# Sparse expert rows scattered to token order, and the low halves of the gate weights made on GpSimd

## The diff under test

The slot table is now made in two parts, first and second choice, so that from each slot both its token and its place in the result (choice times 4,096 plus token) are known. The rows of a sparse item are scattered to their places by two indirect DMAs of GpSimd instead of stored by SP; unused slots go to rows behind. The token gathers are issued five items ahead in GpSimd's program. The additions then read plain loads of SP, one of 256 KB for each tile with both choices, four buffers. The final result is stored in four rounds between the loads, not all behind the last shared item. For the gate weights, ScalarE writes a float32 copy beside the float16 one, GpSimd subtracts, and GpSimd issues the loads of the raw weights.

```diff
-    def low(self, dve, n):
-        dve.wait_ge(self.p_hi, n + 1)
-        for k in range(KD):
-            last = dve.scalar_tensor_tensor(out=self.dst[what][1][:, k, i * 256:(i + 1) * 256],
-                                            in0=self.g.psum[:, n % 6, k * 256:(k + 1) * 256], scalar=self.scale(n, k),
...
+    def high_and_full(self, act, n):
         what, i = self.groups[n]
         act.wait_ge(self.p_t, n + 1)
+        if n >= 4:
+            act.wait_ge(self.p_lo, n - 3)
         for k in range(KD):
+            turned = self.g.psum[:, n % 6, k * 256:(k + 1) * 256]
+            act.activation(self.dst[what][0][:, k, i * 256:(i + 1) * 256], turned, ACT.Copy, scale=self.scale(n, k))
+            last = act.activation(self.full[n % 4][:, k], turned, ACT.Copy, scale=self.scale(n, k))
+        last.then_inc(self.p_full, 1)
+
+    def low(self, pool, n):
+        pool.wait_ge(self.p_full, n + 1)
+        pool.tensor_tensor(self.dst[what][1][:, :, i * 256:(i + 1) * 256], self.full[n % 4],
+                           self.dst[what][0][:, :, i * 256:(i + 1) * 256], ALU.subtract).then_inc(self.p_lo, 1)
...
             def decode():
-                then(dve.tensor_scalar(token_f, rp[:, 0:SLOT_TILES], BATCH * TIME / 2.0, None, ALU.add))
+                by_first, by_second = rp[:, 0:SLOT_TILES], rp[:, SLOT_TILES:2 * SLOT_TILES]
+                then(dve.tensor_copy(place, by_first))
+                then(dve.tensor_tensor(owner, place, by_second, ALU.add))
+                then(dve.scalar_tensor_tensor(out=behind, in0=owner, scalar=0.0, in1=owner, op0=ALU.is_gt, op1=ALU.subtract))
+                then(dve.tensor_scalar(token_f, behind, -1.0, BATCH * TIME / 2.0, ALU.mult, ALU.add))
                 then(dve.tensor_copy(g.tok, token_f))
                 dve.engine_nop().then_inc(tok_ok, 1)
+
+                then(dve.scalar_tensor_tensor(out=behind, in0=owner, scalar=0.0, in1=g.unused, op0=ALU.is_equal, op1=ALU.mult))
+                then(dve.tensor_scalar(place, by_second, 0.0, float(BATCH * TIME), ALU.not_equal, ALU.mult))
+                then(dve.tensor_tensor(place, place, token_f, ALU.add))
+                then(dve.tensor_tensor(place, place, behind, ALU.add))
+                then(dve.tensor_copy(g.place, place))
+                dve.engine_nop().then_inc(pos_ok, 1)
...
             for t in range(per_item * (SHARED - early - 1), TILES):
                 combine(t)
-                if first and groups_done < len(g.gates.groups):
-                    g.gates.low(dve, groups_done)
-                    groups_done += 1
...
-            for t in range(TILES):
-                for k in range(2):
-                    pool.indirect_dma_start(gat[r], None, g.outs, ...)
+            def scatter(n):
+                pool.wait_ge(y_sp, n + 1)
+                for s in range(2):
+                    c = 2 * n + s
+                    pool.indirect_dma_start(g.outs, bass.IndirectOffsetOnAxis(ap=g.place[:, c:c + 1], axis=0),
+                                            yst[n % 2][:, s * D:(s + 1) * D], None).then_inc(y_out[n % 2], 16)
+
+            for n in range(GATHER_AHEAD):
+                gather(n)
+            pool.wait_ge(pos_ok, 1)
+            for n in range(SPARSE):
+                if n + GATHER_AHEAD < SPARSE:
+                    gather(n + GATHER_AHEAD)
+                scatter(n)
+            if first:
+                pool.wait_ge(w_saved, 16 * SAVES)
+                pool.wait_ge(dn_done, 2 * (early + SPARSE))
+                for n in range(4):
+                    g.gates.load(pool, n)
+                for n in range(len(g.gates.groups)):
+                    g.gates.low(pool, n)
+                    if n + 4 < len(g.gates.groups):
+                        g.gates.load(pool, n + 4)
...
+            sp.wait_ge(y_out[0], scatters[0])
+            sp.wait_ge(y_out[1], scatters[1])
+            results = g.outs[0:2 * BATCH * TIME].rearrange("(k t p) d -> p t k d", k=2, p=P)
+            for t in range(TILES):
+                if t >= FETCHES:
+                    sp.wait_ge(added, 2 * (t - FETCHES) + 2)
+                sp.dma_start(gat[t % FETCHES].rearrange("p (k d) -> p k d", k=2), results[:, t]).then_inc(gat_in[t % FETCHES], 16)
+                if final and t % ROUND == FETCHES - 1 and t >= ROUND:
+                    store_result(t // ROUND - 1)
             if final:
+                store_result(TILES // ROUND - 1)
```

More of the change, by code:

```diff
@@ L36 @@
 KEPT = 2
-GATHERS = 8
+FETCHES = 4
+GATHER_AHEAD = 5
 ROUND = 8
@@ L41 @@
 CHUNK = 16
+SAVES = (SPARSE - 3) // 2
 BY_VECTOR = 4
@@ L99, in __init__ @@
             "small_in", "made", "rw_high", "rw_ok", "ident_ok", "shared_in"))
-        self.scaled, self.split_hi, self.split_lo = map(sem, ("scaled", "split_hi", "split_lo"))
+        self.scaled, self.split_hi, self.split_lo, self.token_raw = map(sem, ("scaled", "split_hi", "split_lo", "token_raw"))
     def loads(self, sp):
@@ L135, in constants @@
         pool.iota(g.iota_i[:, c + TILES:c + TILES + P], pattern=[[1, P]], base=0, channel_multiplier=0).then_inc(self.made, 1)
+        pool.iota(g.iota_i[:, c + TILES + P:c + TILES + P + SLOT_TILES], pattern=[[P, SLOT_TILES]],
+                  base=2 * BATCH * TIME - BATCH * TIME // 2, channel_multiplier=1).then_inc(self.made, 1)
         pool.wait_ge(self.made, 4)
@@ L144, in copies @@
         g = self.g
-        dve.wait_ge(self.made, 11)
+        dve.wait_ge(self.made, 12)
         c = NE + SHARED + SPARSE
         dve.tensor_copy(g.iota, g.iota_i[:, 0:c])
-        dve.tensor_copy(g.token, g.iota_i[:, c:c + TILES])
+        dve.tensor_copy(g.ms, g.iota_i[:, c:c + TILES]).then_inc(self.token_raw, 1)
         dve.tensor_copy(g.lanes, g.iota_i[:, c + TILES:c + TILES + P])
+        dve.tensor_copy(g.unused, g.iota_i[:, c + TILES + P:c + TILES + P + SLOT_TILES])
+        dve.wait_ge(self.token_raw, 1)
+        dve.scalar_tensor_tensor(out=g.token, in0=g.ms, scalar=0.0, in1=g.ms, op0=ALU.is_ge, op1=ALU.add)
         dve.tensor_copy(g.ident16, g.ident).then_inc(self.ident_ok, 1)
@@ L217, in __init__ @@
         self.raw_in = [sem(f"gate_raw_in{r}") for r in range(4)]
-        self.p_t, self.p_hi, self.p_lo = sem("gate_transposed"), sem("gate_high"), sem("gate_low")
+        self.p_t, self.p_full, self.p_lo = sem("gate_transposed"), sem("gate_full"), sem("gate_low")
+        self.full = [g.work[:, 4096 + r * 512:4608 + r * 512].rearrange("p (k n) -> p k n", k=KD) for r in range(4)]
     def load(self, sp, n):
@@ L229, in transpose @@
         if n >= 6:
-            pe.wait_ge(self.p_lo, n - 5)
+            pe.wait_ge(self.p_full, n - 5)
         bank = self.g.psum[:, n % 6]
@@ L240, in scale @@
         return WS if self.groups[n][0] == "o" else self.g.nws[:, k:k + 1]
-    def high(self, act, n):
+    def high_and_full(self, act, n):
         what, i = self.groups[n]
         act.wait_ge(self.p_t, n + 1)
+        if n >= 4:
+            act.wait_ge(self.p_lo, n - 3)
         for k in range(KD):
-            last = act.activation(self.dst[what][0][:, k, i * 256:(i + 1) * 256],
-                                  self.g.psum[:, n % 6, k * 256:(k + 1) * 256], ACT.Copy, scale=self.scale(n, k))
-        last.then_inc(self.p_hi, 1)
-    def low(self, dve, n):
-        what, i = self.groups[n]
-        dve.wait_ge(self.p_hi, n + 1)
-        for k in range(KD):
-            last = dve.scalar_tensor_tensor(out=self.dst[what][1][:, k, i * 256:(i + 1) * 256],
-                                            in0=self.g.psum[:, n % 6, k * 256:(k + 1) * 256], scalar=self.scale(n, k),
-                                            in1=self.dst[what][0][:, k, i * 256:(i + 1) * 256],
-                                            op0=ALU.mult, op1=ALU.subtract)
-        last.then_inc(self.p_lo, 1)
+            turned = self.g.psum[:, n % 6, k * 256:(k + 1) * 256]
[3 more added lines that the diff above has]
+    def low(self, pool, n):
+        what, i = self.groups[n]
+        pool.wait_ge(self.p_full, n + 1)
+        pool.tensor_tensor(self.dst[what][1][:, :, i * 256:(i + 1) * 256], self.full[n % 4],
+                           self.dst[what][0][:, :, i * 256:(i + 1) * 256], ALU.subtract).then_inc(self.p_lo, 1)
 def ffn(nc, g, tag, a, out):
@@ L276, in ffn @@
         yst = [g.late[:, 8192 + r * 512:8704 + r * 512] for r in range(2)]
-        gat = [w[:, c:c + D] for c in [*range(0, 1024, D), *range(3072, 4096, D)]]
+        gat = [w[:, c:c + 2 * D] for c in (0, 512, 3072, 3584)]
         spare = [[w, 0, 1024], [g.late, 8192, 9472], [w, 3072, 4096]]
@@ L316, in ffn @@
         (var_ok, std, r_rows, r_t, r_xt, r_hi, r_lo, r_mm, rt, diff_ok, e_ok, member_ok, rank_ok, slots_ok,
-         lanes_ok, tiles_ok, inv_ok, tok_ok, xn_saved, t_done, xt_ok, up_done, tanh_ok, s_ok, hid_ok, h_hi, h_lo, dn_done, y_sh, y_sp,
+         lanes_ok, tiles_ok, inv_ok, tok_ok, pos_ok, xn_saved, t_done, xt_ok, up_done, tanh_ok, s_ok, hid_ok, h_hi, h_lo, dn_done, y_sh, y_sp,
          added) = map(sem, (
```

(63 more changed lines are left out.)

## The program it belongs to

```python
x = x + 0.5 * ffn(layernorm(x))      # 8 x 512 tokens of 256
x = x + attn(layernorm(x))           # gates from W_a, W_v; a scan over time; W_out
x = x + 0.5 * ffn(layernorm(x))

# ffn: a shared expert, and 2 of 8 experts for each token
logits = xf @ router_w.T + experts_bias
rw, sel = top_k(logits, 2);  rw = softmax(rw)
shared_out = (silu(xf @ sw1) * (xf @ sw3)) @ sw2
moe_out[t] = sum_k rw[t, k] * ((silu(xf[t] @ w1[e]) * (xf[t] @ w3[e])) @ w2[e]),  e = sel[t, k]
```

## The kernel as it stood

| | |
|---|---|
| median of 3 runs | 2005.68 us (2005.43 to 2009.68) |
| profiled execution | 2009.04 us, span 2007.3 us |
| busy: PE, DVE, ACT, POOL | 81%, 70%, 42%, 46% of the span |
| gather of result rows (L997), POOL, 128 | mean 981 ns, then 0.30 us to the next |
| gather of token rows (L986), POOL, 156 | mean 947 ns |
| from issue to landing of a gather | 2.8 us (median) |
| subtraction on POOL of 128x1024 float32 (L67) | 2.13 us each |
| shared items beside the additions, second stage | begin at 1941.51 and 1951.47 us on DVE |

### Its profile

How to read it: one execution, slowest core, us unless ns; L and a number is a source line. 1 busy time by engine, 2 the same in 40 slices (tenths; PEclk the granted TensorE clock), 3 DMA queues, 4 the chain that set the end, 5 groups by cost and what they waited for, 6 DMA issues and landing times. The chain is left out here.

```text
span 2007.3 us, 43396 instructions
## 1 busy us (share of the span) xinstructions
PE 1629.2 (81%) x14384; PEld 1271.8 (63%) x14385; DVE 1408.8 (70%) x4222; ACT 842.6 (42%) x1554; POOL 917.3 (46%) x1293
## 2 busy tenths in 40 slices
PE   2573999999994488888888888885277899999983
PEld 2463899999983345555555555553266799999972
DVE  6564454554468479999999999999768445544474
ACT  4553544444433244444444444442252344444430
POOL 1257422222137467777777777775006322222075
PEclk9996999999995799999999999997569999999997
DMA  9500223222235199898989988998070122222135
GB/s 193 196 1 22 64 79 94 94 94 94 89 98 177 51 232 223 230 229 224 223 226 234 226 222 233 223 225 207 11 271 3 48 63 63 63 63 63 45 101 155
DMA packets 214619, 273.67 MB, mean 136 GB/s; under 512 B 78672, under 2 KB 194128, under 8 KB 210128
## 3 DMA queue, kind: packets, MB, share of 16 engines
q1 hardware_dynamic: 200720, 234.65, 43.9%
q0 software_dynamic: 13760, 37.26, 6.8%
HBM read 149.70 MB, written 122.16 MB: 135 GB/s over the span
## 5 line engine op out<-in xcount | busy, mean ns | idle before, releaser
L458 PE MATMUL psum<-work,expert_weights 128*128 128x256 f16 x5280 | 627.4, 277 | 35.6 <-DVE work L872 29.2
L458 PEld LDWEIGHTS psum<-work,expert_weights 128*128 (+1 forms) x5280 | 522.9, 99 | 107.4 <-issue 18.3
L1194 PE MATMUL psum<-gate_weights,work 128*128 128x272 f16 (+1 forms) x3840 | 481.2, 270 | 10.2 <-POOL work L1433 6.9
L1194 PEld LDWEIGHTS psum<-gate_weights,work 128*128 128x128 f16 x3840 | 314.6, 98 | 124.3 <-issue 66.7
L986 POOL DMA_INDIRECT work<-token_rows,tokens_of_slots x156 | 147.7, 947 | 469.1 <-PE psum L383 442.2
L870 DVE SCALAR_TENSOR_TENSOR work<-work,psum 128x512 f32<-128x512 f32 x220 | 150.9, 686 | 290.5 <-ACT work L651 290.3
L473 PE MATMUL psum<-expert_weights,work 128*128 (+1 forms) x2640 | 328.3, 275 | 8.0 <-DVE work L878 8.0
L473 PEld LDWEIGHTS psum<-expert_weights,work 128*128 128x128 f16 x2640 | 255.4, 99 | 38.6 <-issue 7.7
L658 ACT ACTIVATE work<-work 128x512 f16<-128x512 f32 x220 | 138.5, 630 | 336.6 <-DVE work L872 336.6
L878 DVE TENSOR_TENSOR work<-work 128x512 f16<-128x512 f32 x220 | 159.2, 724 | 166.7 <-ACT work L658 166.7
L1342 ACT ACTIVATE expert_weights<-psum 128x544 f32<-128x544 f32 x256 | 159.8, 624 | 202.0 <-PE psum L1227 202.0
(11 more groups left out here) (153 smaller groups left out, 1633.7 us busy)
## 6 DMA issues: line engine op xcount, KB each, us to landing
gates<-expert_weights SPq DMA_DIRECT2D x128, 576.0 KB, 6.5
expert_weights<-gates SPq DMA_DIRECT2D x128, 576.0 KB, 7.5
slot_outputs<-gate_weights SPq DMA_DIRECT2D x78, 256.0 KB, 2.1
expert_weights<-in_w SPq DMA_DIRECT2D x18, 512.0 KB, 10.8
split_weights<-expert_weights SPq DMA_DIRECT2D x18, 512.0 KB, 2.8
expert_weights<-split_weights SPq DMA_DIRECT2D x1, 9216.0 KB, 37.1
token_rows<-gate_weights SPq DMA_DIRECT2D x2, 4096.0 KB, 15.1
expert_weights<-in_W_a SPq DMA_DIRECT2D x17, 256.0 KB, 4.2
```

Source lines behind the costliest of these rows:

```text
L458: last = pe.matmul(ps[:, h, c * ITEM:(c + 1) * ITEM], g.wf[:, bass.ds(wbase + off, P)], xt[par][:, lx, k], start=(i == 0), stop=(i == 5))
L1194: last = pe.matmul(out, left[:, l, k], right[r][:, k], start=(i == 0), stop=(i == 5))
```

## Expected

TensorE was taken to bound the sparse items, with no gain there; the gains were at the ends of the two feed-forward stages: 13 + 12.5 - 1, about 24.5 us less, 1981 us, between 1971 and 1993.

## On the chip

Change in run time: -1.2%.

The changed kernel takes 1983.34 us (median of 4 runs, 1980.35 to 1985.63), the kernel before beside it 2006.89 us: ratio 0.988, 95% interval 0.9862 to 0.9899, so 23.5 us less. The profiled execution of the changed kernel took 1985.63 us, its span is 1983.9 us.

The account below looks back on a forecast made before the run.

Parts of the forecast that it names:

- TensorE's sparse items: Sparse items: TensorE bounds them, no change expected; GpSimd's two gathers and two scatters of about 1.25 us fit into about 8 us.
- The feared 3 us each: Sparse items, way to slower: scattered writes cost about 3 us each, 39 us more, about 2020 us; slower had chance 0.05.
- First stage: End of first feed-forward stage: VectorE done after 33 us, GpSimd ends it near 655 instead of 667.6 us, 13 us less.
- GpSimd's own terms: First stage's end: GpSimd subtracts in about 1.1 us and issues a load in 1.2 us, 19 groups in 44 us.
- the 33 us: First stage's end: VectorE's time after the last shared addition, 23 tiles at about 1.44 us, without low halves and gather waits.
- Second stage, shared items: Second feed-forward stage: shared items beside the additions take 10 us each on VectorE alone, pace stays, perhaps 2 us less.
- Second stage, tail: Second stage's end: additions end near 1984 us, eight stores 5.5 us and about 2 to land; end near 1992, not 2004.5.
- About 1 us for the longer slot table: Slot table: eight or so short VectorE operations add about 1 us on the path of the second stage.

## Looking back

### Why the prediction was right in sum and wrong in three of its terms

Two causes of about the same size make the 23.5 us: plain loads in place of GpSimd's gathers (which the scatter makes possible), and final stores that no longer all stand behind the last shared item. With all 32 final stores put back behind the last load, and the rest of the change kept, the kernel took 1994.7 us: 11.4 us more than the changed kernel (1983.3 us) and 11.4 us less than the kernel before (2006.1 us beside it). With early stores alone, in the kernel before, it took 1998.0 us, 8.1 us less. So early stores bring 8.1 us beside gathers and 11.4 us beside plain loads, and the rest of the change brings 11.4 us with late stores and 14.7 us with early ones: each is worth more with the other. No run has the plain loads alone, so their share is read from the traces.

The largest gain in one place, 13.1 us, is the end of the second feed-forward stage, and there it is the order of the stores. Before, the stores began only at 1982.65 us, when the shared items were done, and their 21.9 us set the end. After, the end is the last token addition plus eight stores, 7.6 us. With the stores late and the plain loads kept, the time from the last shared addition to the end was 24.6 us, against 25.4 us before and 12.3 us after. The plain loads shorten the end of the first stage (6.3 us) and the second stage's shared items (5.6 us): these items took 62.3 us with plain loads whether the stores were early or late, and 68.7 us with gathers and early stores.

- *TensorE's sparse items gain and lose nothing, and GpSimd has room for the scatters.* Right: from 300 to 540 us TensorE is busy 240 of 240 us in both kernels, with GpSimd at 120.6 us. A scatter took 1083 ns on GpSimd and landed in 2.4 us (median), and the trace shows no engine waiting for it. The feared 3 us each did not come.
- *First stage: without the low halves and without waits for gathers VectorE is done 33 us after the last shared addition; then GpSimd ends the stage, 13 us sooner.* This step failed. The stage ended 7.7 us sooner, 6.3 us of it in this stretch, and VectorE ended it, after 49.4 us (608.66 to 658.07) of additions and statistics. GpSimd was done at 649.94. GpSimd's own terms were not what failed: a subtraction took 1.19 us (1.1 predicted) and the issue of a load 0.72 us (1.2 predicted). The prediction took the cost of an addition from a stretch without subtractions on GpSimd, and gave the subtraction to GpSimd as if the two engines were independent. An addition reads two sources in SBUF; beside GpSimd's subtraction, which reads SBUF too, it took 844 ns instead of 478. With the subtraction left out it took 479 ns, and the kernel 1969.5 us; even then VectorE was done only after 38.4 us, not 33, with 3.1 us of waits for loads and 2.2 us for the aggregation of the statistics, which the 33 us do not have. So the moved work of 16 us came back as 17 us of longer additions: with the halves made on VectorE again the kernel took 1979.0 us, no more than the changed one. This part of the change brought nothing; the stretch is shorter because VectorE's idle time before its additions, mostly waits for gathers, fell from 8.0 to 0.8 us.
- The Trainium skill has this rule (page "SBUF — State Buffer", section "Who interferes with whom"): a VectorE instruction with two inputs in SBUF contends with a GpSimd instruction that reads SBUF, and the one that comes second waits until the first is done. By that rule the additions would be held and the statistics, with one input, would not; this trace agrees, 844 against 478 ns for the ones and 428 ns for the others, as before the change (427 ns). Which of the two waits is not settled by the recorded starts: an addition that began at 630.91 us, 0.38 us ahead of the subtraction beside it, still ended 0.29 us after it. Here the measurement decides, and why that addition was held stays open.
- *Second stage, shared items: the pace stays, about 2 us less.* Mis-sized: 5.6 us less. From one shared addition to the next it was 10.53 us on the average of six items before and 9.68 us after. The prediction put VectorE's own chain at 10 us, from two items of the kernel before; it is 9.68 us with plain loads, and before the change waits for gathers came on top in four of the six items, 3.35 us together.
- *Second stage, tail: the last additions end 4 us after the last shared one, then eight stores; 12.5 us less for the whole stage.* The mechanism and these terms were right: the additions ended 4.7 us after it, and eight stores with their landing took 7.6 us (7.5 predicted). The difference was not: it set an end with the landing, 1992 us, against 2004.5 us, where the last store before has been issued but not landed; that execution ended at 2007.3 us. Without the 2 us of the shared items the 12.5 us leave 10.5 us for the tail, and it became 13.1 us shorter; the 2.8 us left out explain the difference.
- *About 1 us for the longer slot table.* The link in question, from the slot table to the gathers, measured 0.8 us: from the start of the last matmuls of the table to the first gather of tokens 2.05 us before, 2.83 us after. The whole stretch up to the first token addition is 1.9 us longer, and the attention 1.0 us; no run told where the other 2 us come from, and in two runs whose code is equal there, the stretch from the start of the second stage to the first of these additions took 474.3 and 476.4 us.

So 24.5 us were predicted and 23.5 measured, and that they lie so close is luck, as the errors cancel: the first stage gave 5.3 us too little (7.7 for 13), the second 5.2 us more than forecast with its longer slot table counted in (16.7 for 11.5), and the attention took 1.0 us more.

### What to carry to other kernels

Before work is moved from VectorE to GpSimd, look at what VectorE runs meanwhile: if its instructions read two operands from SBUF and the moved one reads SBUF as well, they can be held, as the additions were here (844 ns for 478), and the profile shows it as longer instructions, not as waits. Compare the mean duration of one and the same instruction in two stretches. At a kernel's end, ask what can be stored before the last item is done: putting the 32 stores of 0.68 us all behind the last item again cost the changed kernel 11.4 us.

### What was not expected of the hardware

The two-source additions of VectorE were lengthened from 478 to 844 ns on the average by subtractions on GpSimd that fill less than half of the same stretch (22.5 of 50 us); one pair, 1.00 us elsewhere, took 3.98 us. GpSimd's issue of a plain load of 256 KB took 0.72 us, and that of an indirect gather or scatter of 128 rows of 1 KB 0.95 to 1.08 us on the average. Beside these the additions stayed at 478 to 482 ns (479 ns with loads only, 482 ns beside the gathers of the kernel before): of GpSimd's work here it is the subtraction that holds them, not the issue of DMAs.
